# Routing weights reach the expert tiles by row-repeating DMAs; routing begins three tiles sooner

### What does this kernel compute?

```python
scores = sigmoid(h @ gate_weight.T); sc = scores + gate_bias      # 32 experts
# best 2 of 4 groups by their two largest sc, then the best 6 experts in them
tw = take_along_axis(scores, topidx); tw = tw / (tw.sum(-1) + 1e-20) * 0.2
cw = (one_hot(topidx, 32) * tw[..., None]).sum(1)                 # token x expert weight
routed = einsum('te,teh->th', cw, (silu(h @ w_gate) * (h @ w_up)) @ w_down)   # 64 wide each
shared = silu(h @ shared_w_gate) * (h @ shared_w_up) @ shared_w_down          # 64 wide
anchor = one_hot(topidx[:, 0] // 2, 16) picks one of 16 anchor experts, 32 wide
x = x + gb * (routed + shared + 0.1 * anchor)
```

### What was edited?

The 0/1 matrix, its product and the high/low split of the weights go. The 48 x 512 weights of a chunk are written to DRAM by one DMA, and for each of 20 tiles a DMA reads its 2 or 4 rows, repeated over 64 or 32 partitions each, into one of five SBUF buffers of 128 x 512. The shared tile, which needs no weights, becomes a chunk's first tile. Of the next chunk's work, layer norm moves from tiles 0, 1, 4, 5 to 0 to 3, input transposes from 6 to 4, modulation from 7 to 5, logits from 9 to 6, the routing parts from 10 to 19 to 7 to 16, and the weights' transposes from tile 0 of their own chunk to tile 18 of the one before; this chunk's result transposes move from 4 to 8. The stores of the result are issued between the loads.

```diff
--- before.py
+++ after.py
@@ -42,8 +42,10 @@
     SPC = CH // S
     RW = E + L
     NORM_STEPS = 10
+    CB = 5
 
     mod_dram = nc.dram_tensor("mod_rows", (NB, 2 * D), F32, kind="Internal").ap()
+    cw_dram = nc.dram_tensor("cw_rows", (2, RW, CH), F32, kind="Internal").ap()
 
     with ExitStack() as ctx:
         memory = ctx
@@ -65,7 +67,6 @@
         iota_e = sb("iota_e", [P, E])
         unused = sb("unused", [P, 8])
         half_pow = sb("half_pow", [P, TPC])
-        pick = sb("pick", [P, WT, P], F32R)
         wqk_hi = sb("wqk_hi", [P, 2, PAIRS, P], F32R)
         wqk_lo = sb("wqk_lo", [P, 2, PAIRS, P], F32R)
         wv_hi = sb("wv_hi", [P, HD], F32R)
@@ -115,10 +116,10 @@
         idxf = sb("idxf", [P, TPC, TOP_K])
         chosen = sb("chosen", [P, TPC, TOP_K, E])
         hT = chosen[:].rearrange("p k i e -> p (k i e)")[:, 0:CH]
-        cw = sb("cw", [P, TPC, RW])
+        cw = sb("cw", [P, TPC, 2 * RW])
         wsum = sb("wsum", [P, 2, TPC])
-        cw_parts = sb("cw_parts", [P, TPC, 2 * RW], F32R)
-        cwT = sb("cwT", [2 * RW, 2, CH], F32R)
+        cwT = sb("cwT", [RW, CH])
+        cbc = sb("cbc", [P, CB, CH])
 
 
         memory = ExitStack()
@@ -221,11 +222,13 @@
         logit_ps = sem("logit_ps")
         sig_done = sem("sig_done")
         route_step = sem("route_step")
+        cw_padded = sem("cw_padded")
         cwT_ps = sem("cwT_ps")
         cwT_done = sem("cwT_done")
         g_ps = sem("g_ps")
         u_ps = sem("u_ps")
-        c_ps = sem("c_ps")
+        cw_stored = sem("cw_stored")
+        cbc_loaded = [sem(f"cbc_loaded{i}") for i in range(CB)]
         silu_done = sem("silu_done")
         au_done = sem("au_done")
         hid_done = sem("hid_done")
@@ -307,6 +310,9 @@
             body(NCH - 2, 0)
             body(NCH - 1, 1)
 
+        def is_first_chunk(c):
+            return isinstance(c, int) and c == 0
+
         def wait_apart(eng, semaphore, count, cell):
 
 
@@ -318,11 +324,12 @@
             return isinstance(n, int) and n < limit
 
 
-        pG, pU, pC, pY, pX = banks[0:2], banks[2:4], banks[4:6], banks[6], banks[7]
+        pG, pU, pY, pX = banks[0:2], banks[2:4], banks[6], banks[7]
+        TILE = [WT] + list(range(WT))
         LN_AT, INPUT_AT, LOGITS_AT = 0, 2, 4
         ROUTE_FIRST = [(0, 3), (3, 5), (5, 6)]
         LN_STEPS = 13
-        ROUTE_STEPS = 32
+        ROUTE_STEPS = 30
 
         def three(pe, dst, lhs_hi, lhs_lo, rhs_hi, rhs_lo, start=True, stop=True):
             pe.matmul(dst, lhs_hi, rhs_hi, start=start, stop=False)
@@ -352,9 +359,11 @@
             ins.then_inc(logit_ps, 1)
 
         def weight_transposes(pe, c):
+            if is_first_chunk(c):
+                pe.wait_ge(cw_padded, 1)
             pe.wait_ge(route_step, c * ROUTE_STEPS + ROUTE_STEPS)
             for k in range(TPC):
-                ins = pe.transpose(pX[0:2 * RW, k * P:(k + 1) * P], cw_parts[:, k, :].bitcast(F32), ident[:])
+                ins = pe.transpose(pX[0:2 * RW, k * P:(k + 1) * P], cw[:, k, :], ident[:])
             ins.then_inc(cwT_ps, 1)
 
         def input_high(act, c, par):
@@ -365,11 +374,13 @@
             act.wait_ge(logit_ps, c + 1)
             act.activation(sig[:], pX[:, 0:TPC * E].rearrange("p (k e) -> p k e", k=TPC), ACT.Sigmoid).then_inc(sig_done, 1)
 
-        def weights_in(act, c, par):
+        def weights_in(act, c):
             act.wait_ge(cwT_ps, c + 1)
-            act.activation(cwT[:, par, :], pX[0:2 * RW, :], ACT.Copy).then_inc(cwT_done, 1)
-
-        ROUTE_AT = [0, 3, 7, 12, 16, 18, 20, 21, 22, 27, 32]
+            if not (isinstance(c, int) and c == 0):
+                act.wait_ge(cw_stored, c * 16)
+            act.activation(cwT[:], pX[0:RW, :], ACT.Copy).then_inc(cwT_done, 1)
+
+        ROUTE_AT = [0, 3, 7, 12, 16, 18, 20, 21, 22, 27, 30]
         ROUTE_PARTS = len(ROUTE_AT) - 1
         LARGEST = 17
 
@@ -464,12 +475,12 @@
 
                 lambda: dve.tensor_tensor(cw[:, :, E:RW], chosen[:, :, 0, 0:E:2], chosen[:, :, 0, 1:E:2], ALU.add),
                 lambda: dve.tensor_scalar(cw[:, :, E:RW], cw[:, :, E:RW], ANCHOR_ALPHA, None, ALU.mult),
-                lambda: dve.tensor_copy(cw_parts[:, :, 0:RW], cw[:]),
-                lambda: dve.tensor_tensor(cw_parts[:, :, RW:2 * RW], cw[:], cw_parts[:, :, 0:RW].bitcast(F32), ALU.subtract),
             ]
             assert len(steps) == ROUTE_STEPS
             if part == 0:
                 dve.wait_ge(sig_done, c + 1)
+                if is_first_chunk(c):
+                    dve.memset(cw[:, :, RW:2 * RW], 0.0).then_inc(cw_padded, 1)
             for n in range(ROUTE_AT[part], ROUTE_AT[part + 1]):
                 if n in (LARGEST, LARGEST + 1):
                     wait_apart(dve, route_step, base + n, 6 + n - LARGEST)
@@ -498,28 +509,19 @@
                 for w, (dst, free, done) in enumerate(((pG[q], silu_done, g_ps), (pU[q], au_done, u_ps))):
                     if not below(T, 2):
                         pe.wait_ge(free, T - 1)
-                    three(pe, dst[:], wgu_hi[:, w, t, :], wgu_lo[:, w, t, :], hT_hi[:, par], hT_lo[:, par]).then_inc(done, 1)
-
-            def weights_out(T, t, par, c):
-
-                if t >= 2:
-                    pe.wait_ge(hid_done, T - 1)
-                elif not below(T, FT):
-                    pe.wait_ge(hid_done, T - 2)
-                if t == 0:
-                    pe.wait_ge(cwT_done, c + 1)
-                pe.matmul(pC[t % 2][:], pick[0:2 * RW, t, :], cwT[:, par, :], start=True, stop=True).then_inc(c_ps, 1)
+                    three(pe, dst[:], wgu_hi[:, w, TILE[t], :], wgu_lo[:, w, TILE[t], :], hT_hi[:, par],
+                          hT_lo[:, par]).then_inc(done, 1)
 
             def down(T, t, c):
                 pe.wait_ge(hid_done, T + 1)
                 if t == 0 and not (isinstance(c, int) and c == 0):
                     pe.wait_ge(yT_done, c)
-                pe.matmul(pY[:], wd[:, t, :], hid[:, t % 3], start=(t == 0), stop=(t == FT - 1)).then_inc(down_done, 1)
+                pe.matmul(pY[:], wd[:, TILE[t], :], hid[:, t % 3], start=(t == 0), stop=(t == FT - 1)).then_inc(down_done, 1)
 
             def result_transposes(c):
                 pe.wait_ge(yT_done, c + 1)
-                if not (isinstance(c, int) and c == NCH - 1):
-                    pe.wait_ge(cwT_done, c + 2)
+                if not (isinstance(c, int) and c >= NCH - 2):
+                    pe.wait_ge(sig_done, c + 3)
                 for k in range(TPC):
                     ins = pe.transpose(pX[:, k * P:(k + 1) * P], yT[:, k * P:(k + 1) * P], ident[:])
                 ins.then_inc(yT_ps, 1)
@@ -529,30 +531,28 @@
                 for t in range(FT):
                     T = c * FT + t
                     gate_up(T, t, par, (FT * par + t) % 2)
-                    if t == 0:
+                    if t == 0 and first:
                         weight_transposes(pe, c)
-                        if not first:
-                            down(T - 3, FT - 3, c - 1)
-                    if t < WT:
-                        weights_out(T, t, par, c)
                     if t >= 3:
                         down(T - 3, t - 3, c)
-                    elif t and not first:
+                    elif not first:
                         down(T - 3, t - 3 + FT, c - 1)
-                    if t == 4 and not first:
+                    if not last:
+                        if t == 4:
+                            pe.wait_ge(cwT_done, c + 1)
+                            input_transposes(pe, c + 1)
+                        if t == 6:
+                            logits(pe, c + 1, 1 - par)
+                    if t == 8 and not first:
                         result_transposes(c - 1)
-                    if not last:
-                        if t == 6:
-                            if not first:
-                                pe.wait_ge(y_done, c)
-                            input_transposes(pe, c + 1)
-                        if t == 9:
-                            logits(pe, c + 1, 1 - par)
+                    if t == FT - 3 and not last:
+                        if not first:
+                            pe.wait_ge(y_done, c)
+                        weight_transposes(pe, c + 1)
 
             each_chunk(pe, chunk)
             for t in (FT - 3, FT - 2, FT - 1):
                 down((NCH - 1) * FT + t, t, NCH - 1)
-            pe.wait_ge(y_done, NCH - 1)
             result_transposes(NCH - 1)
 
         def ffn_scalar(act):
@@ -579,13 +579,15 @@
                     if t == 3 and not first:
                         result_out(c - 1)
                     gate_silu(T, (FT * par + t) % 2)
-                    if t == 0:
-                        weights_in(act, c, par)
+                    if t == 0 and first:
+                        weights_in(act, c)
                     if not last:
+                        if t == 5:
+                            input_high(act, c + 1, 1 - par)
                         if t == 7:
```

(58 more changed lines are left out.)

### What does the profiler show before the change?

One profiled execution on the slowest core, in us unless ns is written; L12 is line 12 of the kernel. 1 busy time (PEld: TensorE's weight loads), 2 busy tenths in 40 slices (PEclk: granted clock), 3 DMA queues, 4 the chain that ended last, 5 costly groups with the idle time before them and its releaser, 6 DMA issues.

```text
span 1907.4 us, 40047 instructions
## 1 busy us (share of the span) xinstructions
PE 1881.5 (99%) x11380; PEld 1416.6 (74%) x11380; DVE 1447.6 (76%) x5787; ACT 1066.6 (56%) x3356; POOL 326.8 (17%) x483
## 2 busy tenths in 40 slices
PE   7999999999999999999998999999999999999999
PEld 5788888888888888888886666666666666666665
DVE  5888887878787887878786777777777777777774
ACT  4887877778787877778774333333233333332332
POOL 4422222222222222222220000000000000000000
PEclk9999999999999999999998999999999999999999
DMA  8100000000000000000000000000000000000000
GB/s 215 28 7 3 6 4 5 6 3 6 3 6 3 6 4 5 6 3 6 0 2 1 3 4 7 6 6 6 6 6 1 6 6 6 6 6 6 6 1 12
DMA packets 26059, 20.00 MB, mean 10 GB/s; under 512 B 6753, under 2 KB 23297, under 8 KB 25985
## 3 DMA queue, kind: packets, MB, share of 16 engines
q1 hardware_dynamic: 25984, 19.20, 3.8%
HBM read 14.97 MB, written 4.23 MB: 10 GB/s over the span
## 4 chain that ended last, share of the span: by engine, by line
PE 97%; DVE 2%; DMA 1%; issue 0%; ACT 0%; POOL 0%; SPq 0%; ACTq 0%; DVEq 0%; POOLq 0%
PE bank L328 25%; PE bank L329 20%; PE bank L330 19%; PE bank L517 15%; PE bank L980 11%; PE bank L511 4%; PE bank L930 1%; PE bank L999 1%; PE bank L357 0%; PE bank L524 0%; PE bank L344 0%; DMA mod_rows<-s_sb 0%; DVE s_sb L1208 0%; DVE qk_lo L1185 0%; DMA s_sb<-n_L_ffn_gate_weight_dram 0%
## 5 line engine op out<-in xcount | busy, mean ns | idle before, releaser
L1085 ACT ACTIVATE s_sb<-s_sb,smin 128x256 f32<-128x256 f32 (+1 forms) x1024 | 457.5, 448 | 181.8 <-DVE smin L1208 181.5
L565 ACT ACTIVATE act_sb<-bank 128x512 f32<-128x512 f32 x336 | 200.6, 597 | 545.4 <-PE bank L330 545.3
L1208 DVE CUSTOM_DVE_ANT_0 s_sb<-bank,causal 128x256 f32<-128x256 f32 (+1 forms) x1024 | 322.8, 353 | 153.0 <-issue 132.3
L328 PE MATMUL bank<-hT_hi,wgu_hi 128*128 128x512 f32 x672 | 379.1, 564 | 0.6 <-DVE x_all L1215 0.6
L597 DVE TENSOR_TENSOR prod_sb<-bank,act_sb 128x512 f32<-128x512 f32 x336 | 231.4, 689 | 167.4 <-PE bank L330 120.5
L517 PE MATMUL bank<-hid,wd 128*128 128x512 f32 x672 | 342.8, 591 | 0.0
L821 POOL TENSOR_TENSOR vn<-v_sb,rz 128x256 f32<-128x256 f32 x256 | 157.3, 615 | 697.4 <-DVE rz L1197 697.4
L330 PE MATMUL bank<-hT_hi,wgu_lo 128*128 128x512 f32 x672 | 266.9, 397 | 0.0
L329 PE MATMUL bank<-hT_lo,wgu_hi 128*128 128x512 f32 x672 | 264.5, 394 | 0.0
L607 DVE TENSOR_TENSOR hid<-bank,prod_sb 128x512 f32<-128x512 f32 x320 | 220.2, 688 | 45.0 <-PE bank L517 36.3
L328 PE MATMUL bank<-qk_hi 64*128 64x256 f32 (+1 forms) x1024 | 243.9, 301 | 0.8 <-DVE qk_lo L1185 0.6
(11 more groups left out here) (170 smaller groups left out, 3486.7 us busy)
## 6 DMA issues: line engine op xcount, KB each, us to landing
mod_bc<-mod_rows SPq DMA_DIRECT2D x32, 128.0 KB, 2.9
out_dram<-x_all SPq DMA_DIRECT2D x16, 256.0 KB, 2.3
stage<-in_L_attn_W_qkv_dram SPq DMA_DIRECT2D x1, 1536.0 KB, 7.9
stage<-in_L_attn_W_o_dram SPq DMA_DIRECT2D x1, 512.0 KB, 8.9
s_sb<-in_L_wmod_dram SPq DMA_DIRECT2D x1, 384.0 KB, 2.9
x_all<-in_L_attn_x_dram SPq DMA_DIRECT2D x1, 256.0 KB, 3.6
stage<-L_ffn_anchor_w_gate_dram SPq DMA_DIRECT2D x1, 256.0 KB, 7.8
stage<-n_L_ffn_anchor_w_up_dram SPq DMA_DIRECT2D x1, 256.0 KB, 7.9
```

Source lines behind the costliest of these rows:

```text
L328: pe.matmul(dst, lhs_hi, rhs_hi, start=start, stop=False)
L565: act.activation(act_sb[:, q], pG[q][:], ACT.Silu).then_inc(silu_done, 1)
L1085: ins = act.activation(s_sb[:, n, cols], s_sb[:, n, cols], ACT.Exp, bias=smin[:, n, k:k + 1], scale=-1.0, accum_out=zsum[:, j % 2, k, h:h ...
L1208: ins = dve.tensor_tensor_reduce(s_sb[:, n, cols], pS[h][:, cols], causal[:, cols], 1.0, 3e38, ALU.add, ALU.min, smin[:, n, k:k + 1])
```

### How fast was the old version?

| | |
|---|---|
| median of 3 runs | 1911.83 us (1909.08 to 1913.2) |
| the profiled execution's own time | 1909.13 us |
| its span | 1907.4 us |
| granted TensorE clock, mean | 0.993 of full speed |
| busy: PE, DVE, ACT, POOL | 99%, 76%, 56%, 17% |
| chain that ended last | PE 97%, DVE 2%, DMA 1% |
| of it the expansion product, L511 | 4% |
| DVE `prod_sb` L597 and `hid` L607, 128x512 each | 689 and 688 ns |
| DVE busy in slices of the feed-forward stage | 7 to 8 tenths |
| DMA over the span | 20.00 MB, mean 10 GB/s |

### What was predicted before the run?

The prediction took TensorE, never idle for long from about 1029 us on, to bound the feed-forward stage. From 1912 us it took 75 for the products, added 5 for the first chunk and 10 for logits stalls: 1852 us, range 1836 to 1880.

### Did it help?

The kernel now needs 37.9% more time.

The changed kernel takes 2635.67 us (median of 4 runs, 2635.10 to 2635.96) against 1912.51 us for the kernel before: ratio 1.3786, 95% interval 1.3762 to 1.381. It is slower by 723 us, where 1852 us had been forecast.

What follows compares the result with a forecast made beforehand.

Steps and rivals of the forecast that it cites:

- the loads would stay hidden: Feed-forward stage: 320 loads of 256 KB, each with about five tiles, 11 us, to land, were expected to add no waiting.
- The prediction's way to a slower kernel: Feed-forward loads come one per 2.9 us, 58 us a chunk against 55; kernel ends near 1960 us; chance of slower 0.08.
- TensorE's product worth 75 us, on the chain: Feed-forward tiles: dropping 320 expansion products saves 0.24 to 0.25 us of issue time each, 75 us in all.
- VectorE still fits: Feed-forward tiles: VectorE's operation, now from SBUF, keeps it busy some 1.9 us of a tile shrunk to 2.25 us.
- Logits two tiles after the input transposes: Routing: 3.6 us of other engines' work against TensorE's 3.0 us stalls it 0.7 us in 15 chunks, plus 10 us.
- The first chunk without a lead: Start of the feed-forward stage: copy, store and first load are not covered in the first chunk, plus 5 us once.
- The sum: Whole kernel: 1912 - 75 + 5 + 10 = 1852 us, with chance 0.89 of being faster.

### Why was the prediction wrong?

**The main cause: the load of a tile's weights ran on two of the sixteen DMA engines.** Its source is 2 rows, each repeated over 64 partitions, and two engines carried it: while such loads ran the DMA share was 0.13 of sixteen engines at 49 GB/s, one 256 KB load each 5.35 us, against a tile that TensorE needs 2.24 us for. The stage went from 55 to 100 us a chunk. With the same load cut into one DMA per row, with the count waited for to match and more issues but nothing else changed, the kernel took 1850.95 us: 785 us gone with bytes, pieces and repeated rows the same. With one DMA per tile, but eight copies of each row in DRAM, it took 1857.88 us, with two copies, a share of 0.26 and 98 GB/s, which is four engines, 1900.0 us. In the changed kernel VectorE waited for the load of 319 of 320 weighed tiles, with a DMA per row for that of one.

**The step that failed** is that the loads would stay hidden: 2.3 us for a 256 KB contiguous store and 2.9 us for a 128 KB row-repeating load were taken as the price of the new 256 KB loads, and five buffers as five tiles of time, 11 us, for each. Both rows are of DMAs whose slowest dimension is 128 long. The new loads have 2 or 4 there, and bytes and pieces alone did not show it. In place of being hidden, the loads came 5.35 us apart, and VectorE waited 953 us for them. More buffers would not have helped, by argument (no run changed their number): they give a load more time to land, but loads that come 5.35 us apart fill any number of buffers at 5.35 us a tile. The prediction's way to a slower kernel, loads that don't overlap and come one per 2.9 us, was given a chance of 0.08 and named the right wait; its 1960 us was too small, since its price was again the row of a 128 KB load with a slowest dimension of 128.

**TensorE's product worth 75 us, on the chain:** borne out by the kernel with a DMA per row. A tile fell from 2.50 to 2.24 us there, 0.26 us with 0.24 to 0.25 us forecast. In whole kernels: with the new order and TensorE's product kept 1915.43 us, with the new order and a DMA per row 1850.95 us. That is 64.5 us; the second also has 7 us more of waiting ahead of the logits and 2 us at the first load, so that the product itself is worth about 74 us.

**VectorE still fits:** yes. The product with the weights takes 0.69 us from SBUF, as it did from PSUM. With a DMA per row VectorE was busy 76% of the stage, and TensorE waited for a bank that it held only once, 1.8 us at the first load.

**Logits two tiles after the input transposes: 0.7 us in 15 chunks.** The mechanism was right, and the size nearly: with a DMA per row TensorE waited for the low part of the input 10.1 us in 15 waits, 0.67 us in the chunk looked at. The forecast set 3.6 us of other engines' work against 3.0 us of TensorE's, which is 0.6 and not 0.7 us; in that chunk the two were 3.9 and 3.3 us. With the product kept, and so longer tiles, this wait was 2.9 us and the new order cost 3 us in all.

**The first chunk without a lead: 5 us.** With a DMA per row VectorE waited 2.9 us for the first load and TensorE 1.8 us for VectorE, so this was set somewhat high.

**The sum:** 1852 us is close to what the kernel with a DMA per row took, 1850.95 us; the kernel as changed is 784 us above 1852. The sum was right for another kernel than the one that was measured.

**The lower granted clock is a follower, not the cause.** TensorE's clock was 0.82 on average from 1030 to 1830 us, moving between the levels of 2.4 and 1.2 GHz: 0.55 in one stretch of 10 us, 1.00 in another. It made TensorE's records longer (the first product of a gate or up group 728 ns in place of 564), but TensorE was at rest ahead of them for 363 us, nearly all of it waiting for banks that VectorE held. With a DMA per row the clock was 0.99 in that stage again, with nothing else changed.

### What carries over to other kernels?

Before a DMA is priced by its bytes, look at the slowest dimension of both its access patterns: a row pair repeated over partitions is written naturally as 2 x 64 x 512, and that put 256 KB on two engines. Write it as one DMA per row, or lay the source out so that this dimension is a multiple of 16; here 16, 32 and 64 gave the fast loads, 2 and 4 the slow ones. Check the DMA share of a window too: here a flat 0.13 or 0.26 with no pauses was a transfer on two or four engines. By the same argument as above, more buffers raise the time that a load may take, not the rate at which loads come.

### What did the runs show of the hardware?

One DMA engine moved about 24.5 GB/s in 2 KB pieces, DRAM to SBUF: 49 GB/s at a share of 0.13, read as two engines, and 98 GB/s at 0.26, read as four. When such engines were behind, the issue on the queue took about as long as the load (5.08 us in the median, against 0.45 to 0.52 us for spread loads), and what stood behind it in the queue landed late: the chunk's 96 KB store in 10.5 us, against 1.9 us with a DMA per row, and the 256 KB result in 14.7 us, against 2.3 us in the kernel before. Repeated reads of one DRAM row are not served one after another: 128 KB made of 64 reads of one row landed in 2.9 us, 256 KB in which a row is read 8 times in 3.3 us. What a repeated read costs against one that is not repeated no run here shows, as the 128 KB load of the attention stage, also 2.9 us, repeats one row too.
